# Sums over the expert groups moved from TensorE to GpSimd, with a new order of the work

**Profile.** How to read it: one execution, slowest core, us unless ns; L and a number is a source line. 1 busy time by engine, 2 the same in 40 slices (tenths; PEclk the granted TensorE clock), 3 DMA queues, 4 the chain that set the end, 5 groups by cost and what they waited for, 6 DMA issues and landing times. The chain is left out here.

```text
span 2448.8 us, 32156 instructions
## 1 busy us (share of the span) xinstructions
PE 2152.3 (88%) x9824; PEld 951.2 (39%) x9824; DVE 1398.3 (57%) x1892; ACT 1471.7 (60%) x1518; POOL 237.9 (10%) x397
## 2 busy tenths in 40 slices
PE   2567999898999989899998989999898999989886
PEld 1223344343434434343443434344343444434332
DVE  4554565747556474756657475664747556472422
ACT  1114665766666676766666566656766665675664
POOL 2101001010100101010010101001010100101000
PEclk8687999999999999999999999999999999999999
DMA  4002242333324232332423233232323323232442
GB/s 97 9 28 82 69 115 86 96 90 93 110 79 112 80 98 87 103 101 84 110 74 99 86 103 99 86 102 83 96 89 97 105 80 105 86 94 83 112 125 69
DMA packets 119720, 220.44 MB, mean 90 GB/s; under 512 B 34496, under 2 KB 64064, under 8 KB 119616
## 3 DMA queue, kind: packets, MB, share of 16 engines
q1 hardware_dynamic: 119616, 219.42, 31.3%
HBM read 164.79 MB, written 20.97 MB: 76 GB/s over the span
## 5 line engine op out<-in xcount | busy, mean ns | idle before, releaser
L547 ACT ACTIVATE g<-hp,b1t 128x1024 f32<-128x1024 f32 x1024 | 1083.4, 1114 | 568.7 <-PE hp L1095 566.2
L1095 PE MATMUL hp<-ts,w1s 128*128 128x512 f32 x2048 | 745.6, 468 | 97.6 <-ACT g L547 97.5
L942 DVE SCALAR_TENSOR_TENSOR cw<-rp,b2t,wbs 128x1024 f32<-128x1024 f32 x256 | 328.2, 1282 | 430.0 <-PE rp L1109 404.2
L1109 PE MATMUL rp<-g,w 128*32 128x512 f32 x4096 | 516.1, 623 | 56.5 <-DVE cw L942 25.5
L1095 PEld LDWEIGHTS hp<-ts,w1s 128*128 128x128 f32 x2048 | 350.4, 191 | 531.3 <-ACT g L547 296.2
L1009 PE MATMUL mp<-c,fwk 128*128 128x512 f32 x512 | 243.8, 605 | 8.0 <-ACT AT L473 4.5
L1109 PEld LDWEIGHTS rp<-g,w 128*32 128x32 f32 x4096 | 110.1, 111 | 331.2 <-issue 258.9
L1049 PE MATMUL mp<-c,fwv 128*128 128x512 f32 x512 | 227.2, 592 | 1.2 <-ACT s L489 1.2
L438 POOL TENSOR_TENSOR c<-c 128x1024 f32<-128x1024 f32 x64 | 120.7, 1895 | 240.1 <-ACT c L520 237.7
L1049 PEld LDWEIGHTS mp<-c,fwv 128*128 128x128 f32 x512 | 97.0, 190 | 106.4 <-issue 102.5
L1009 PEld LDWEIGHTS mp<-c,fwk 128*128 128x128 f32 x512 | 95.2, 191 | 108.0 <-issue 86.8
(11 more groups left out here) (158 smaller groups left out, 2010.4 us busy)
## 6 DMA issues: line engine op xcount, KB each, us to landing
wbs<-wd SPq DMA_DIRECT2D x1024, 128.0 KB, 2.6
ts<-c SPq DMA_DIRECT2D x512, 64.0 KB, 2.0
xt<-in_L_attn_x SPq DMA_DIRECT2D x16, 512.0 KB, 4.8
c<-in_L_attn_x SPq DMA_DIRECT2D x16, 512.0 KB, 4.4
xps<-c SPq DMA_DIRECT2D x16, 512.0 KB, 3.7
xpf<-xps SPq DMA_DIRECT2D x16, 512.0 KB, 3.8
out<-comb SPq DMA_DIRECT2D x16, 512.0 KB, 2.8
wd<-c SPq DMA_DIRECT2D x16, 256.0 KB, 2.1
```

What stands on the lines that cost most here:

```text
L547: sc.activation(g[:, i % GS], hp[i % 2][:, :, :], ACT.Gelu, bias=b1t[:, e:e + 1]).then_inc(s["g_ok"], 1)
L942: ve.scalar_tensor_tensor(cw[:, u % CW], rp[:, :, :], b2t[:, gg:gg + 1], wbs[:, i], ALU.add, ALU.mult).then_inc(s["c_ok"], 1)
L1095: t = te.matmul(hp[i % 2][:, h, :], w1s[:, e, :], ts[:, 2 * q + h, :], start=True, stop=True)
L1109: t = te.matmul(rp[HD * j:HD * j + HD, i, :], w2[:, EG * gg + j, :], g[:, (EG * u + j) % GS, i, :], start=True, stop=True)
```

**Starting point.**

- time, median of 3 runs: 2453.38 us (2452.49 to 2453.7)
- profiled execution: 2450.57 us
- its span: 2448.8 us
- TensorE busy: 2152.3 us (88%)
- ScalarE busy: 1471.7 us (60%)
- VectorE busy: 1398.3 us (57%)
- GpSimd busy: 237.9 us (10%)

**Task.**

```python
x = x + _layernorm(_L0_attn_ref(_layernorm(x, axis=-1), ...), axis=-1)
x = x + _layernorm(_L0_ffn_ref(_layernorm(x, axis=-1), ...), axis=-1)

# _L0_attn_ref, x [4, 2048, 256]
x = x + lif(time_mix(layer_norm(x, ln1_s, ln1_b), ...))      # k, v, r projections; wkv scan over time; Wo; spikes
x = x + lif(channel_mix(layer_norm(x, ln2_s, ln2_b), ...))   # square(relu(xk @ Wk)) @ Wv, gated

# _L0_ffn_ref, H = 8 heads, E = 16 experts, K = 2, HD = 32, I = 128
h = x @ Wm + bm
t = h.reshape(bs * L_ * H, HD)
logits = t @ expert_emb
w = jax.nn.softmax(logits, axis=-1)
topw, topi = jax.lax.top_k(w, K)
hmid = jax.nn.gelu(jnp.einsum('td,edi->tei', t, W1) + b1, approximate=False)
eo = jnp.einsum('tei,eio->teo', hmid, W2) + b2
sel = jnp.take_along_axis(eo, topi[:, :, None], axis=1)
comb = (sel * topw[:, :, None]).sum(axis=1)
out = comb.reshape(bs, L_, d)
return out @ Wo + bo
```

**Modification.** VectorE writes the product of the first group of each pair of heads into a new tile `acc`, one slot for each pair, and the other three into four buffers `cw`. GpSimd adds those into `acc` in place, twelve adds a chunk (`a1` to `a15` without every fourth). `combine` then folds only the four row blocks of `acc`. `q0` comes eight turns later than before. On ScalarE the exponentials are cut in two groups, the first of them ahead of the copy of `r`. The list of the loop is new, and the parts before and behind the loop walk lists of their own; the second preparation of weights on VectorE is cut in three and merged into the first chunk.

```diff
+TMP = 4
+ADDS = 12
+Q0_AT, CB0_AT = 44, 43
...
-MIX = """xl st0 sm0 ap0 t1 at ct d1 mxk mxv mxr k k_ ke v v_ ve r r_ re o dl ex pq nm y u u_ li ft sm1 fl""".split()
...
+MIX = """xl st0 sm0 ap0 t1 at ct d1 mxk mxv mxr k k_ ke v v_ ve o dl ex r r_ re ex2 pq nm y u u_ li ft sm1 fl""".split()
...
-MERGED = """l0 l1 d2 e0 q1 l2 e1 l3 w0 xl cb1 e2 e3 out mx2 l4 l5 r2 z r2_ e4 y0 e5 l6 rr e6 c0 l7 f0 f0_ e7 l8 l9 y1 g0 w1
-c1 f1 e8 l10 e9 e10 l11 f1_ st0 e11 sm0 l12 g1 e12 l13 y2 l14 f2 e13 l15 w2 e14 f2_ e15 l16 c2 ap0 g2 e16 s0 s1
...
+TAIL = "xb q1 cb1 out z n5 fz st".split()
...
+MERGED = """xl l0 d2 e0 l1 l2 e1 l3 e2 q1 e3 l4 l5 mx2 cb1 out r2 z e4 w0 e5 r2_ rr y0 l6 w1 e6 l7 f0 e7 c0 f0_ l8 l9 y1 e8
+st0 e9 l10 g0 l11 w2 f1 e10 e11 l12 f1_ e12 c1 l13 g1 s0 y2 l14 f2 e13 w3 l15 e14 e15 f2_ c2 g2 l16 e16 l17 sm0
+ap0 t1 y3 l18 s1 at ct d1 f3 mxk c3 e17 mxv l19 a1 e18 f3_ xb e19 l20 mxr l21 e20 e21 w4 g3 y4 c4 w5 w6 l22 l23
...
+FIRST = """xl st0 sm0 ap0 t1 at ct d1 mxk mxv mxr pb0 k k_ ke v v_ ve o dl pb1 ex r r_ re ex2 pq nm y pb2 u u_ li ft sm1 fl""".split()
+FILL1 = """d2 mx2 xl r2 r2_ rr f0 f0_ g0 f1 f1_ g1 s0 f2 f2_ g2 f3 st0 f3_ sm0 g3 ap0 t1 at ct kv s1 kv1 s2 kv2 s3 kv3 d1
+mxk mxv mxr gt k k_ xf li2 ap3 ap4 ke v v_ ve ft2 o dl r fl2 xs ex r_ pq re ex2 nm t4 yt pj pj_ th tl0 tl1 sp0 y
+lg u ra rb u_ rc li rd wT wc ws ft sm1 fl sp1""".split()
+FILL2 = """l0 d2 l1 e0 e1 l2 w0 e2 mx2 l3 e3 l4 e4 l5 y0 e5 l6 l7 e6 e7 c0 l8 w1 l9 r2 xl e8 r2_ st0 y1 e9 rr l10 l11 e10
+e11 sm0 f0 w2 f0_ l12 c1 ap0 l13 g0 f1 f1_ y2 e12 g1 l14 f2 c2 e13 l15 e14 f2_ l16 s0 a1 e15 g2 s1 l17 e16 t1 w3
...
+DRAIN1 = """l0 e0 d2 l1 e1 l2 l3 e2 q1 mx2 e3 l4 w0 cb1 l5 out r2 r2_ e4 z w1 y0 e5 n5 l6 l7 rr e6 e7 c0 f0 f0_ l8 l9 g0 e8
...
+DRAIN2 = """l0 w0 e0 l1 l2 e1 q1 cb1 e2 l3 out z l4 e3 l5 y0 e4 e5 l6 l7 w1 c0 e6 l8 e7 l9 w2 y1 e8 c1 l10 e9 e10 w3 l11 e11
...
-        cw = sb("cw", [P, CW, 2, N])
+        cw = sb("cw", [P, TMP, 2, N])
+        acc = sb("acc", [P, NP, 2, N])
...
             def experts(m):
-                yield from ()
+                for u in range(UNITS):
+                    q, gg = u // NG, u % NG
+                    if gg:
+                        j = 3 * q + gg - 1
+                        yield f"a{u}"
+                        pool.wait_ge(s["c_ok"], m * UNITS + u + 1)
+                        if gg > 1:
+                            pool.wait_ge(s["acc_ok"], m * ADDS + j)
+                        pl.tensor_tensor(acc[:, q], acc[:, q], cw[:, j % TMP], ALU.add).then_inc(s["acc_ok"], 1)
...
+                yield "ex"
+                x = Steps(act, s["act_wkv"], n, 4)
+                act.wait_ge(s["wkv"], n * WKV + 6)
+                x.did(sc.activation(cols(A2), DL, ACT.Exp))
+                x.did(sc.activation(F, DL, ACT.Exp, scale=-1.0))
                 yield "re"
                 act.wait_ge(s["k_ps"], n * 3 + 3)
                 q.did(sc.activation(TH, mseg, ACT.Tanh, scale=0.5))
                 q.end()
-                yield "ex"
-                q = Steps(act, s["act_wkv"], n, 4)
-                act.wait_ge(s["wkv"], n * WKV + 6)
-                q.did(sc.activation(cols(A2), DL, ACT.Exp))
-                q.did(sc.activation(F, DL, ACT.Exp, scale=-1.0))
+                yield "ex2"
                 for k in range(KB):
-                    q.did(sc.activation(blk(E_, k), blk(DL, k), ACT.Exp, bias=uw[:, k:k + 1], scale=-1.0))
-                q.end()
+                    x.did(sc.activation(blk(E_, k), blk(DL, k), ACT.Exp, bias=uw[:, k:k + 1], scale=-1.0))
+                x.end()
+
...
-                    if i == TURNS // 2 + 3:
+                    if i == CB0_AT:
...
                 p = Steps(dve, s["wpre"], 0, WPRE_B, WPRE_A)
+                yield "pb0"
                 dve.wait_ge(s["w_b"], B_LOADS * 16)
                 p.did(ve.tensor_scalar(fwv[:, :, :], fwv[:, :, :], 0.25, None, ALU.mult))
                 dve.wait_ge(s["w_c"], C_LOADS * 16)
...
                 p.did(ve.tensor_copy(w1s[:, :, :], w1raw))
                 p.did(ve.tensor_reduce(mean_w[:, 0:KB], fo[:, :, :], AX.X, ALU.add))
                 p.did(ve.tensor_reduce(mean_w[:, KB:KB + 1], bo_b[:, :], AX.X, ALU.add))
+                yield "pb1"
+                p.settle()
+                for r in (1, 3):
+                    q = slice(HD * r, HD * r + HD)
+                    p.did(ve.tensor_tensor(w1s[q, :, :], w1raw[q, :, :], w1s[q, :, :].bitcast(F32), ALU.subtract))
+                yield "pb2"
                 p.did(ve.memset(embs[:, :, :], 0.0))
+                p.did(ve.tensor_scalar(mean_w[:, :], mean_w[:, :], 1.0 / C, None, ALU.mult))
                 p.settle()
-                p.did(ve.tensor_scalar(mean_w[:, :], mean_w[:, :], 1.0 / C, None, ALU.mult))
                 for r in range(4):
                     q = slice(HD * r, HD * r + HD)
                     p.did(ve.tensor_copy(embs[q, r, :], embf[q, :]))
-                    if r % 2:
-                        p.did(ve.tensor_tensor(w1s[q, :, :], w1raw[q, :, :], w1s[q, :, :].bitcast(F32), ALU.subtract))
-                p.settle()
                 for k in range(KB):
                     p.did(ve.tensor_scalar(fo[:, k, :], fo[:, k, :], mean_w[:, k:k + 1], None, ALU.subtract))
                 p.did(ve.tensor_scalar(bo_b[:, :], bo_b[:, :], mean_w[:, KB:KB + 1], None, ALU.subtract))
...
                 q.did(ve.tensor_tensor(wgt, hh, xx, ALU.mult))
...
-            def experts(m):
+            def experts(m, first=False):
...
-                    if u % CW == 0:
-                        dve.wait_ge(s["cm_ps"], START["cm_ps"] + m * 2 + u // CW)
-                    gg = u % NG
-                    ve.scalar_tensor_tensor(cw[:, u % CW], rp[:, :, :], b2t[:, gg:gg + 1], wbs[:, i],
-                                            ALU.add, ALU.mult).then_inc(s["c_ok"], 1)
+                    q, gg = u // NG, u % NG
+                    j = 3 * q + gg - 1
+                    if gg == 0:
+                        dve.wait_ge(s["cm_ps"], START["cm_ps"] + m * 2 - 1 + q // 2)
+                    elif not first or j >= TMP:
+                        dve.wait_ge(s["acc_ok"], m * ADDS + j - TMP + 1)
+                    ve.scalar_tensor_tensor(cw[:, j % TMP] if gg else acc[:, q], rp[:, :, :], b2t[:, gg:gg + 1],
+                                            wbs[:, i], ALU.add, ALU.mult).then_inc(s["c_ok"], 1)
...
-            run(MERGED, mix(0, first=True))
-            prepare_b()
-            run(MERGED, mix(1), channel(0, first=True))
-            run(MERGED, mix(2), channel(1), experts(0))
+            run(FIRST, mix(0, first=True), prepare_b())
+            run(FILL1, mix(1), channel(0, first=True))
+            run(FILL2, mix(2), channel(1), experts(0, first=True))
             with dve.Fori(3, NCH) as n:
                 run(MERGED, mix(n), channel(n - 1), experts(n - 2), tail(n - 3))
...
-            run(MERGED, channel(NCH - 1), experts(NCH - 2), tail(NCH - 3))
-            run(MERGED, experts(NCH - 1), tail(NCH - 2))
-            run(MERGED, tail(NCH - 1))
+            run(DRAIN1, channel(NCH - 1), experts(NCH - 2), tail(NCH - 3))
+            run(DRAIN2, experts(NCH - 1), tail(NCH - 2))
+            run(TAIL, tail(NCH - 1))
...
-                pe.wait_ge(s["c_ok"], m * UNITS + CW * c + CW)
-                for gg in range(NG):
-                    for r in range(4):
-                        t = te.matmul(rp[HD * r:HD * r + HD, c, :], stack[:, :], cw[:, (r // 2) * NG + gg, r % 2, :],
-                                      start=gg == 0, stop=gg == NG - 1)
+                pe.wait_ge(s["acc_ok"], m * ADDS + 6 * c + 6)
+                if c == 0:
+                    pe.wait_ge(s["c_ok"], m * UNITS + Q0_AT // EG - 1)
+                for r in range(4):
+                    t = te.matmul(rp[HD * r:HD * r + HD, c, :], stack[:, :], acc[:, 2 * c + r // 2, r % 2, :],
+                                  start=True, stop=True)
                 t.then_inc(s["cm_ps"], 1)
...
-                    if u == CW:
+                    if u == Q0_AT // EG - 1:
...
-                    if i == TURNS // 2 + 4:
+                    if i == Q0_AT:
...
+            for bank in range(2):
+                take_mp(None, 0, bank)
```

More of the change, by code:

```diff
@@ L35 @@
 EXPERTS = [f"{a}{i}" for i in range(64) for a in ("l", "e")]
-TAIL = "xb out z n5 e5 st".split()
-MERGED = """l0 l1 d2 e0 q1 l2 e1 l3 w0 xl cb1 e2 e3 out mx2 l4 l5 r2 z r2_ e4 y0 e5 l6 rr e6 c0 l7 f0 f0_ e7 l8 l9 y1 g0 w1
-c1 f1 e8 l10 e9 e10 l11 f1_ st0 e11 sm0 l12 g1 e12 l13 y2 l14 f2 e13 l15 w2 e14 f2_ e15 l16 c2 ap0 g2 e16 s0 s1
-l17 n5 w3 t1 y3 at l18 xb d1 ct e17 f3 e18 w4 c3 l19 f3_ e19 l20 l21 e20 y4 g3 mxk e21 l22 k e22 l23 e23 k_ w5
-l24 ke mxv e24 c4 mxr l25 y5 o e25 s2 w6 l26 fz st kv s3 c5 l27 e26 l28 kv1 e27 e28 l29 kv2 kv3 y6 l30 gt dl c6
@@ new lines @@
+MERGED = """xl l0 d2 e0 l1 l2 e1 l3 e2 q1 e3 l4 l5 mx2 cb1 out r2 z e4 w0 e5 r2_ rr y0 l6 w1 e6 l7 f0 e7 c0 f0_ l8 l9 y1 e8
```

(56 more changed lines are left out.)

**Outcome.** Change in run time: -2.7%.

The changed kernel takes 2385.85 us (median of 4 runs, 2382.46 to 2393.67) against 2453.54 us for the kernel before: 67.7 us less, ratio 0.9729 with a 95% interval of 0.9705 to 0.9753.

The account below looks back on a forecast made before the run. The prediction took TensorE to bound the loop. From 2453 us it took 87 for removed matmuls, 10 for order and 20 before the loop, giving 2336, then said 2342 us for returning gelu waits; range 2295 to 2395 us.

Parts of the forecast that it names:

- TensorE bounds the loop, and what shortens its program shortens the kernel: In the loop: TensorE is busy 138.31 of 150 us, so cutting its work cuts the kernel's time.
- the 87 us that the prediction had for the removed matmuls: In the combines: 8 of 32 matmul records stay, saving about 87 us, 5.5 us a chunk, nearly all on the path.
- No slowing of either engine by the adds: GpSimd's twelve adds a chunk, some 23 us, fit its idle time beside VectorE's 1282 ns products, slowing neither engine.
- The new order is worth 10 us of waits, the fill 20 us: Loop order saves 10 us of TensorE's gelu and copy waits; dividing preparation and interleaving chunks 0 and 1 saves 20 us.
- Late adds would hold TensorE up: Late GpSimd adds hold VectorE's buffers and second-layer matmuls: four 2 us waits a chunk, 128 us, about 2490 us; slower 0.06.

**Why the prediction was right in direction and range, and wrong in its terms.**

The main cause of the 67.7 us is the new order of the work; the sum moved to GpSimd added little. The runs took three parts apart. The new lists of the work, with the old number of matmuls and next to no adds, took the kernel to 2401.84 us, 47 to 52 us less (against 2449.15 us for the kernel before beside that run, 2453.54 us beside the changed kernel). Leaving out three of four fold matmuls then took it to 2342.2 us, another 60 us. The full length of GpSimd's adds took it back up to 2385.85 us, 44 us. Moving the sum to GpSimd is thus worth only some 16 us net in the new lists, and in the old lists it alone made the kernel 152 us slower (2604.49 us). The last two parts depend on each other: with the old number of matmuls full adds cost only 16 us (2418.16 against 2401.84 us), and beside full adds the removed matmuls are worth only 32 us (2418.16 against 2385.85 us); the net is the same. The first part is measured on a stand-in: its folds read the accumulated tile, and GpSimd still did adds of 8 columns.

- **"TensorE bounds the loop, and what shortens its program shortens the kernel"** held with a discount. The combines of a turn fell from 7.28 to 2.13 us of TensorE's time. That shortened a turn by 4.07 us when the adds were small (141.67 to 137.60 us), and by only 2.34 us beside the full adds (142.23 to 139.89 us). Over the kernel it was 60 and 32 us, not the 87 us that the prediction had for the removed matmuls. It had set aside 6 us for time that comes back as waits for gelu, and those did not move: in twelve turns beside full adds they are 91.3 us with the folds done four times and 91.6 us with the folds done once. Of the 61.8 us of folds taken out of these turns 21.4 us came back as other idle time, 14.9 us of it waiting for late products, and 12.4 us as longer matmuls at a granted clock of 0.99 instead of 1.00.
- **"No slowing of either engine by the adds"** is the step that failed. The prediction expected the adds to run beside VectorE's products for nothing, as GpSimd's multiply did. The products do run at an unchanged 1282 ns, but they read PSUM and one SBUF tile. Other VectorE instructions were held until an add ended (one of 0.16 us took 0.84 us and ended at 973.43 us, the add beside it at 973.40 us): a 0.405 us `tensor_scalar` took up to 2.477 us, the scaled residual sum of the output up to 2.572 us instead of 0.474 us. VectorE's busy time rose by 78.5 us for the same 1892 instructions, and with the adds cut to 8 columns it fell by 103.8 us and the time by 44 us. With full-length adds whose result nothing reads, the kernel took 2389.35 us, as the changed kernel, so it is not late sums that cost. GpSimd's add itself was mis-sized too, 2389 ns on the mean and not 1895 ns. The Trainium skill, page "SBUF — State Buffer", section "Who interferes with whom", says that a VectorE instruction with two SBUF inputs, or in a two-port mode, and a GpSimd instruction that reads SBUF share a port pair that one of them holds for its whole length, and that other VectorE instructions are not touched. The trace agrees: the products, which have one SBUF tile as input, stay within 1258 to 1287 ns.
- **The sign stood in the trace of the kernel before.** There a `tensor_scalar` of VectorE, which usually takes 403 ns, took 2049 to 2080 ns in 14 of 64 cases, each beside one of GpSimd's squares (min/median/max ns):

```profile
L627 DVE TENSOR_SCALAR s<-xt,mv_a,rs x64: 399/403/2080, 20.9 to 2090.9; 128x256 f32<-128x256 f32 x64
```

- **"The new order is worth 10 us of waits, the fill 20 us"** was too low as a pair (30 against 47 to 52 us), and near for the fill. The first output sum starts at 336.1 us after and 354.5 us before, 18.4 us. The drain, not priced at all, gave 9.6 us with the new lists alone. In the loop these lists alone gave 15.4 us in twelve turns, 6.8 us of it less idle time of TensorE and 8.6 us less busy time for the same matmuls, at a granted clock of 0.99 instead of 0.98. The waits moved in another way than told: those for gelu grew (62.9 to 89.7 us in these turns), while those for the copy of a combined half (21.7 us) and for VectorE's products (22.0 us) went, and 14.5 us for another of ScalarE's tiles came. The new list places the first combine away from ScalarE's exponentials, which the old list had ahead of its copy.
- **"Late adds would hold TensorE up", the prediction's way to a slower kernel (about 2490 us),** was the right danger, but not the main place. With the sum alone in the old lists (2604.49 us) TensorE waited in each turn 4.4 us for the copy of the first combine, 2.7 us for an add and 2.7 and 2.2 us for VectorE. The granted clock of those turns fell to 0.91, and the turn grew from 142.96 to 155.44 us.

That the time fell inside the stated range is in part luck, as errors of opposite sign met in it: the lists gave 17 to 22 us more than told, the folds 27 us less, and the adds, told as free, cost 44 us.

What stays open: the 44 us are shown to come with GpSimd being busy, and the trace shows held VectorE instructions ahead of the late product. In the twelve turns the full adds bring TensorE 16.9 us more idle time, 14.9 us of it twelve waits for that product, and 10.7 us more busy time for the same 6793 matmul records. The other part of the 44 us, 8.2 us up to the second output sum and 6.1 us behind the 14th, was not followed to its waits.

**What to carry to other kernels.**

Before work goes to an idle GpSimd, look at the maximum, not the mean, of those VectorE instructions that already run beside it in the trace, and try its long instructions where VectorE reads PSUM, not where it works from SBUF to SBUF; no run here moved the adds to such places. A shorter instruction gains nothing when the next engine's list sets the end: here, in the old list, 2.58 us less in a combine returned as 2.57 us more of waiting for ScalarE's copy; in the new list that wait is gone. So a change of work and a change of order have to be tried together, and each alone, before either is judged.

**What the runs showed of the hardware that was not expected.**

- A wait can cost TensorE more than its length. Behind 1.25 us of waiting for a product, with 1.54 and 0.29 us of waiting for gelu shortly ahead of it, the second-layer matmuls of a unit took 3.32 us at a granted clock of 0.57, mostly at 1.2 GHz, where they take 1.92 us at 1.00, that is 2.4 GHz; behind 4.38 us of waiting they took 3.38 us. Not every wait does it: in the kernel before, behind 1.81 us with a whole combine of 3.64 us shortly ahead of it, they took 1.93 us. With the sum alone in the old lists the clock was 0.91 over twelve turns. The Trainium skill, page "TensorE: Matmul & The Clock Gate", section "What's actually happening", says that the clock stands at half unless activity releases it; the stretch at 0.57 here does follow waits.
- GpSimd's add of two 128x1024 tiles takes 2371 ns at the median and 2338 ns at the least, its multiply of such a tile with itself 1895 ns; the prediction had taken the one for the other.
